# Relative attention: the projection's place in TensorE's order of a tick

### Which function is being tuned?

```python
def _L1_attn_ref(x, Wq, Wk, Wv, Wo, bo, w, v):
    q, k, val = (proj(Wq), proj(Wk), proj(Wv))
    R_hat = (1.0 + jnp.exp(vv)) / (1.0 + jnp.exp(vv - wv * R))
    scores = jax.nn.relu(jnp.einsum('bhqd,bhkd->bhqk', q, k)) * R_hat[None]
    scores = jnp.where(causal[None, None], -jnp.inf, scores)
    attn = jax.nn.softmax(scores / np.sqrt(hd).astype(x.dtype), axis=-1)
    ctx = jnp.einsum('bhqk,bhkd->bhqd', attn, val)
    ctx = ctx.transpose(0, 2, 1, 3).reshape(b, n, h * hd)
    return ctx @ Wo + bo
...
h = h + _L1_attn_ref(_layernorm(h, axis=-1), ...)
```

### What does the change do?

In PE's tick, `at_tick(b, i, fill)` moves from behind the product with the values to just behind the scores, ahead of the turning. PE does the same instructions; the orders of the other engines are the same.

```diff
                         pe.matmul(scores[t], q_st[:, parity, t * P:(t + 1) * P], k_st[:, parity, s, 0:n],
                                   start=True, stop=True).then_inc(s_done, 1)
+                at_tick(b, i, fill)
                 if has(h, 3):
                     g = h - 3
                     pe.wait_ge(p_masked, g + 1)
...
                     if keys[-1] == TT - 1:
                         mm.then_inc(o_done, QUAD)
-                at_tick(b, i, fill)
```

### Where does the old version spend its time?

The page is one execution under the profiler, slowest core; times in us unless marked ns, Lnnn a source line. Parts: engine busy times, 40 slices in busy tenths (PEclk is TensorE's granted clock), DMA queues, the critical chain, the costliest instruction groups (busy, mean ns, idle before and its releaser), DMA issues. The chain is left out here.

```text
span 2368.0 us, 41040 instructions
## 1 busy us (share of the span) xinstructions
PE 2020.4 (85%) x13087; PEld 1637.5 (69%) x13087; DVE 1619.7 (68%) x4682; ACT 1335.6 (56%) x2662; POOL 730.9 (31%) x839
## 2 busy tenths in 40 slices
PE   3999999999999999958885397389889988788992
PEld 3899989998998899836564275256666666555881
DVE  4776766667666766446775497698888889676235
ACT  3455555555555555524564586388888989621330
POOL 6211111111111111133264577122222222266452
PEclk8999999999999999979997599599999999989996
DMA  6910000001000000023233252633333322153556
GB/s 118 189 36 10 12 28 1 4 8 37 1 0 10 3 1 0 1 86 55 37 61 63 77 148 100 211 83 83 84 85 84 80 74 74 29 158 129 161 164 249
DMA packets 212273, 167.68 MB, mean 71 GB/s; under 512 B 109185, under 2 KB 170161, under 8 KB 212081
## 3 DMA queue, kind: packets, MB, share of 16 engines
q1 hardware_dynamic: 192608, 121.80, 20.1%
q0 software_dynamic: 14240, 38.35, 5.2%
q10 hardware_dynamic: 5232, 5.14, 0.6%
HBM read 91.07 MB, written 74.14 MB: 70 GB/s over the span
## 5 line engine op out<-in xcount | busy, mean ns | idle before, releaser
L655 PE MATMUL psum_o<-w_s,hid_s 128*128 128x256 f32 x3072 | 387.2, 285 | 3.6 <-DVE hid_s L529 3.6
L637 PE MATMUL psum_h<-xn2T_s,w_s 128*128 128x512 f32 x1536 | 383.6, 399 | 2.2 <-ACT hid L445 1.6
L655 PEld LDWEIGHTS psum_o<-w_s,hid_s 128*128 128x128 f32 x3072 | 374.0, 188 | 5.7 <-DVE hid_s L529 4.3
L444 ACT ACTIVATE hid_s<-psum_h,b 128x512 fp32r<-128x512 f32 x256 | 176.3, 689 | 326.6 <-PE psum_h L637 311.6
L637 PEld LDWEIGHTS psum_h<-xn2T_s,w_s 128*128 128x128 f32 x1536 | 282.3, 189 | 78.0 <-ACT hid L445 18.7
L2170 DVE CUSTOM_DVE_ANT_0 ra_z<-ra_psum_s,rhat 128x128 f32<-128x128 f32 (+3 forms) x512 | 226.8, 481 | 42.3 <-PE ra_psum_s L2310 40.9
L2120 ACT ACTIVATE ra_z<-ra_z,ra_nm 128x128 f32<-128x128 f32 (+3 forms) x512 | 245.4, 560 | 0.0
L2048 POOL TENSOR_SCALAR_AFFINE_SELECT ra_z<-ra_z 128x512 f32<-128x512 f32 x128 | 81.6, 637 | 388.1 <-DVE ra_z L2206 388.1
L529 DVE TENSOR_TENSOR hid_s<-hid,hid_s 128x1024 fp32r<-128x1024 f32 x128 | 156.2, 1224 | 35.7 <-ACT hid L445 34.6
L445 ACT ACTIVATE hid<-psum_h,b 128x512 f32<-128x512 f32 x256 | 174.2, 680 | 0.0
L2206 DVE TENSOR_SCALAR ra_z<-ra_z,ra_em 128x128 f32<-128x128 f32 (+3 forms) x512 | 163.3, 382 | 0.9 <-issue 0.5
(11 more groups left out here) (403 smaller groups left out, 4249.0 us busy)
## 6 DMA issues: line engine op xcount, KB each, us to landing
ex_slots<-blank SPq DMA_DIRECT2D x1, 10296.0 KB, 33.7
ex_zT<-ex_slots SPq DMA_DIRECT2D x78, 132.0 KB, 2.2
ex_rows<-ex_slots SPq DMA_DIRECT2D x8, 1056.0 KB, 9.6
w<-in_L_tok_w SPq DMA_DIRECT2D x8, 1024.0 KB, 7.7
ra_scratch<-ra_hi SPq DMA_DIRECT2D x32, 256.0 KB
ra_scratch<-ra_lo SPq DMA_DIRECT2D x32, 256.0 KB
ra_q_st<-ra_scratch SPq DMA_DIRECT2D x128, 64.0 KB, 1.9
ra_k_st<-ra_scratch SPq DMA_DIRECT2D x128, 64.0 KB, 2.0
```

The costliest lines, as they stand in the source:

```text
L444: act.activation(hid_s[:, 0, m, :], psum_h[:, m % 2, :], ACT.Gelu, bias=b1[:, m:m + 1])
L637: mm = pe.matmul(psum_h[:, m % 2, :], w1_s[:, w_part, k, m * P:(m + 1) * P], xn2T_s[:, x_part, k, :], start=(n == 0 and k == 0), stop=(n = ...
L655: mm = pe.matmul(psum_o[:, t // 2, (t % 2) * D:(t % 2 + 1) * D], hid_s[:, h_part, m, t * P:(t + 1) * P], w2_s[:, w_part, m, :], start=(at ...
```

### How long did it take before?

| | us |
|---|---|
| median of three runs | 2370.24 (2370.21 to 2370.58) |
| profiled execution, its own time | 2370.39 |
| its span in the trace | 2368.0 |
| ticks of the attention, about | 1521 to 2068 |
| in 1590 to 2010 (420 us): DVE waits for scores | 36.9 |
| same stretch: ACT waits for the turning | 21.7 |
| same stretch: ACT waits for the negated maxima | 21.6 |
| in 1660 to 1730 (70 us) busy: PE, DVE, ACT | 62.06, 62.40, 61.81 |

### What was predicted before the run?

The prediction took a closed loop of ACT, DVE and PE to bound ticks with wide projections, 7.4 us against 4.72; 76 us for 28 fills and some 90 for 56 others made 165 in all, giving 2535 us, range 2485 to 2590.

### What happened to the run time?

New time over old: 1.0945, so slower.

The changed kernel takes 2595.85 us (median of four, 2590.70 to 2600.92) against 2370.35 us: slower by 225.5 us, ratio 1.0945 with a 95% interval of 1.0920 to 1.0971. The profiled execution has a span of 2591.2 us. The instructions are the same 41040, and up to 1521 us the two traces agree (PE busy 1317.49 us of it, 1318.41 before). The attention runs from about 1521 to 2290 us, where it ended at about 2068.

The account below looks back on a forecast made before the run.

Parts of the forecast that it names:

- the circle's length: Tick with a wide projection: read, subtraction, projection, turning, copies, exponentials in series, 7.4 us against 4.72, 2.7 us more per tick.
- ACT's order has no slack: Attention ticks: ground for thinking little of the opposite case, in which slack in ACT absorbs the later turning.
- DVE's 36.9 us of waiting for scores: Opposite case: this wait sets the tick and vanishes as scores follow the turning sooner, about 2333 us; chance of faster 0.02.
- 28 ticks after a q or k projection: Four fills of each of seven head batches follow a subtraction: 28 x 2.7 = 76 us more.
- The other 56: Fills in ticks lacking the subtraction, short transposes or finding their bank free: 0.5 to 2.3 us each, mean 1.6, some 90 us.
- the ticks without a projection: Attention ticks with no fill: said to recover little, being bound by ACT and DVE themselves.
- The likeliest case: Whole kernel: 165 us more in all, predicted 2535 us; chance of slower 0.96.
- the upper part of the range: Whole kernel, range 2485 to 2590 us: its upper part if more idle time also lowers PE's granted clock.

### Why the prediction had the direction and missed the size

**The main cause.** A wait for a reader was put ahead of the work that the same reader waits for. All projections share one bank of PSUM, and each is read only in the tick after it was made, by ACT (for q and k by DVE as well, the output by DVE alone); ACT's read there stands behind its copies and exponentials of the tick before. With the projection ahead of the turning (PE's transposes of the probabilities), PE cannot turn before that read is done, and ACT cannot copy and exponentiate before PE turns: read, subtraction, projection, turning, copies, exponentials, next read, one after the other, 7.40 us for a tick at full clock where 4.72 had been. The waits of this circle also let PE's granted clock fall, which is some 59 of the 225.5 us. Shown by keeping PE's new order and letting ACT and DVE read in the tick that makes the projection: the kernel took 2351.98 us, so the whole loss of 225.5 us was gone. With ACT's read alone moved it took 2405.95 us, since DVE's late reads (the subtraction, and the addition of the output) still closed a shorter circle of 6.0 us.

**Right: the direction, and the circle's length.** The prediction added up 7.4 us for a tick after a q or k projection from the trace before; the trace after has 7.40 in those at full clock, and with the clock held it is 7.41 in three of the four of a middle batch. It also said that ACT's order has no slack to absorb the late turning, and that DVE's 36.9 us of waiting for scores would not turn into a gain. In the stretch of 1590 to 2230 of the changed kernel these waits are 201.4 us.

**Right at full clock: the sum.** The prediction had 165 us for the circle and the other ticks. With useless transposes that kept PE's granted clock at 1.00, the kernel took 2537.02 us, 168 us over the kernel before as measured beside it (2368.93). That the total came out so close is in part luck: inside it two terms were off by about 10 us each, in opposite directions. Its 28 ticks after a q or k projection were to cost 76 us: from one of ACT's large copies to the next, the four of a middle batch are 30.1 us in place of 17.8, and with the first batch (29.4 in place of 17.0) that makes 86 over seven batches. The other 56 were to cost 90, which leaves 82. That is a net figure: the ticks without a projection, said to recover little, did recover some, in two of them together 2.2 us of each middle batch, 13 us in all (4.87 to 3.57 and 4.43 to 3.56).

**Wrong: the clock was no term of the sum.** The likeliest case was reckoned with every matmul at the speed of the rows, and a fall of the granted clock was only named as what might lead to the upper part of the range, which left 55 us for it (2590 - 2535). The step that failed is this one. The circle makes PE wait 2.0 to 3.5 us for the subtraction in each of the 24 such ticks from 1590 to 2230, and the granted clock went from 1.00 to between 0.86 and 0.91. In one tick the projection took 2.72 us in place of 1.98 and the turning 2.24 in place of 1.25, and both lie in the circle, so that this tick became 8.98 us. That the waits bring the fall is shown by the useless transposes: put into the waits, they kept the clock at 1.00 from 1600 to 2200. The fall cost 59 us (2595.85 against 2537.02 with the clock held), more than the room left, and the measured time lies 6 us above the range. The Trainium skill says of this, in "TensorE: Matmul & The Clock Gate", "Part 1: The HAM clock gate", that "the default state is throttled, and activity releases the throttle". By that rule, a PE that is given useless work gets its clock back; the trace agrees: 1.00 with the useless transposes in the windows (1700 to 1800 and 2000 to 2100) in which it was 0.86 and 0.91 without.

**What was not the cause.** The projection's own length ahead of the turning, 1.8 us for a wide one, would have put the kernel whose ACT and DVE read in the tick that makes the projection at about 2490 us; it took 2351.98. And the wait at an earlier place of PE's tick as such is small: with the projection behind the turning and ahead of the product with the values the kernel took 2389.56 us, 21 us over the kernel before.

### What carries over to other kernels?

When work that waits for a reader is moved ahead in one engine's order, list what the reader itself does between two reads: if any of it waits for work that now stands behind the move, the two engines run in turns, and the tick is the sum of the circle, to be added up from the rows. Where the circle makes PE wait in every tick, the sum needs a term for its clock, and the lines at the lower clock stand in the circle too. The single bank was no obstacle here once it was read in the tick that fills it (2351.98 us): move the readers along with the writer.

### What did the runs show that was not expected?

- Useless work made the kernel faster: 2128 instructions more on PE brought 59 us, though in a turn of the circle at full clock ACT waits 3.73 us with it and without.
- The length of PE's wait just before a projection does not tell at which clock it runs. In the changed kernel one took 1.98 us after a wait of 3.48 us (at 1736.67) and the next 2.59 after a wait of 2.33 (at 1744.08). The first q projection of one batch took 3.45 us (at 1632.32), with a granted clock of 0.59 in 1632 to 1636, though no wait of PE from 1600 on had been over 2.5 us. Which waits bring the fall was not separated.
- The changed order with both readers moved is faster than the kernel before by 17 us (ratio 0.9919). From copy to copy, the gain is mainly in ticks 7, 8 and 14 of a middle batch (4.71 to 3.72, 4.87 to 3.09, 4.43 to 3.56), while tick 13 lost (3.80 to 4.44). In part the runs separate it: the changed kernel with its late reads already has 3.56 us in tick 8 and 3.57 in tick 14, so PE's order gives tick 14 its gain and tick 8 most of its gain. Tick 7 is 8.62 there and needs ACT's earlier read: with that alone moved as well it is 3.73. What the earlier reads would give with PE's old order was not run.
